# Shifting the keys on GpSimd and summing a dense matrix by nine additions

**Profile.** How to read it: one execution, slowest core, us unless ns; L and a number is a source line. 1 busy time by engine, 2 the same in 40 slices (tenths; PEclk the granted TensorE clock), 3 DMA queues, 4 the chain that set the end, 5 groups by cost and what they waited for, 6 DMA issues and landing times. The chain is left out here.

```text
span 1666.2 us, 24758 instructions
## 1 busy us (share of the span) xinstructions
PE 1423.7 (85%) x8462; PEld 1103.5 (66%) x8463; DVE 1016.5 (61%) x1866; ACT 554.9 (33%) x1276; POOL 199.8 (12%) x324
## 2 busy tenths in 40 slices
PE   4889898999496479718888869999969999999997
PEld 3577776865243245418777755555548998999997
DVE  7688887257511559989999965513244563364264
ACT  4588881003410351014555541310022222232232
POOL 0122220400110000000000005000013412111200
PEclk8899998999799669959999989999989999999999
DMA  6000001133599615001312010100012001000011
GB/s 158 1 0 0 0 0 57 48 110 119 179 368 392 192 48 106 30 1 31 61 31 61 1 67 16 30 1 0 0 41 66 11 20 39 20 20 16 23 47 47
DMA packets 78374, 102.47 MB, mean 62 GB/s; under 512 B 33898, under 2 KB 58599, under 8 KB 77167
## 3 DMA queue, kind: packets, MB, share of 16 engines
q1 hardware_dynamic: 76242, 93.14, 18.6%
q0 software_dynamic: 1280, 6.29, 1.0%
q10 hardware_dynamic: 770, 1.92, 0.4%
HBM read 90.33 MB, written 11.01 MB: 61 GB/s over the span
## 5 line engine op out<-in xcount | busy, mean ns | idle before, releaser
L1564 PE MATMUL ps<-B,gat_room 125*125 125x97 f32 x1600 | 199.2, 282 | 76.2 <-DVE gat_room L1524 76.2
L1564 PEld LDWEIGHTS ps<-B,gat_room 125*125 125x125 f32 x1600 | 186.7, 194 | 89.1 <-DVE gat_room L1524 86.6
L554 PE MATMUL ps<-gat_room,expert_w 125*128 125x250 bf16 x1600 | 182.4, 272 | 21.8 <-ACT expert_w L588 21.8
L554 PEld LDWEIGHTS ps<-gat_room,expert_w 125*128 125x128 bf16 x1600 | 152.9, 98 | 46.0 <-ACT expert_w L588 29.7
L1317 DVE CUSTOM_DVE_ANT_0 g_junk<-g_srow,MN 125x1250 bf16<-125x1250 f32 x90 | 137.9, 1532 | 22.3 <-DMA g_srow<-ald 15.4
L1519 ACT ACTIVATE gat_room<-gat_room,g_scol 125x1250 f32<-125x1250 f32 x80 | 106.9, 1338 | 106.2 <-DVE gat_room L1513 106.2
L588 ACT ACTIVATE expert_w<-expert_w,g_act_edges 125x128 bf16<-125x128 bf16 x400 | 127.7, 390 | 41.0 <-DVE expert_w L513 41.0
L1513 DVE SCALAR_TENSOR_TENSOR gat_room<-g_ab,g_scol 125x1250 f32<-125x1250 f32 x80 | 120.8, 1511 | 5.0 <-PE ps L1564 4.4
L1524 DVE SCALAR_TENSOR_TENSOR gat_room<-gat_room,CT 125x1250 f32<-125x1250 f32 x80 | 116.4, 1455 | 1.4 <-ACT gat_room L1519 1.3
L1506 PE MATMUL ps<-gat_room,A 128*125 128x384 f32 x240 | 80.3, 499 | 0.0
L1506 PE MATMUL ps<-gat_room,B 128*125 128x384 f32 x240 | 79.4, 494 | 0.0
(11 more groups left out here) (366 smaller groups left out, 2840.3 us busy)
## 6 DMA issues: line engine op xcount, KB each, us to landing
expert_w<-in_L_ffn_wi_dram SPq DMA_DIRECT2D x10, 1152.0 KB, 9.9
g_ab<-abd SPq DMA_DIRECT2D x9, 1093.8 KB
arena<-in_L_ffn_wo_dram SPq DMA_DIRECT2D x8, 1152.0 KB, 13.1
gat_room<-in_L_ffn_wi_dram SPq DMA_DIRECT2D x6, 1152.0 KB, 13.2
expert_w<-in_L_ffn_wo_dram SPq DMA_DIRECT2D x6, 1152.0 KB, 13.9
g_srow<-ald SPq DMA_DIRECT2D x9, 546.9 KB
A<-in_L_gnn_W_dram SPq DMA_DIRECT2D x12, 384.0 KB, 5.5
gat_room<-in_L_gnn_W_dram SPq DMA_DIRECT2D x4, 1152.0 KB, 12.2
```

What stands on the lines that cost most here:

```text
L554: last = nc.tensor.matmul(sums[:, off:off + T * WIN], A[:, h, i, g, :], G[:, h, g, :], start=False, stop=True, skip_group_check=True)
L1564: last = nc.tensor.matmul(ps[:NT, bank, at:at + C + 1], P[:, i % PR, t * NT:(t + 1) * NT], hx[:, s, h, :], start=(s == 0 and t % GO == 0), ...
```

**Old kernel.**

| what | before |
|---|---|
| median of 3 runs | 1666.27 us (1663.2 to 1671.33) |
| profiled execution: its time; its span | 1667.39 us; 1666.2 us |
| busy over the span: PE, DVE, ACT, POOL | 1423.7, 1016.5, 554.9, 199.8 us |
| 155 to 205 us, in the windows: PE, DVE, ACT, POOL busy; granted clock | 44.95, 44.28, 40.46, 14.51 us; 1.00 |
| 255 to 305 us, behind them: PE, DVE busy; granted clock | 42.87, 25.74 us; 0.90 |
| the shift of the ramp, L527: runs, first and last start | 50; 48.9 and 253.3 us |
| GpSimd's fetches of `key`, L493: runs, mean | 100, 404 ns (single ones 0.19 or 0.64 us) |
| GpSimd's fetches of `mine`, L491: runs, mean | 100, 214 ns |
| one tile of `hw` (L697, 12 products) from 273.72 us on | 2.85 us |

**Task.**

```python
deg = segment_sum(ew, col, num_segments=n) + 1.0        # col: destination
dinv = rsqrt(deg)
norm = dinv[row] * ew * dinv[col]
agg = segment_sum(norm[:, None] * x[row], col, num_segments=n)
return agg + (dinv * dinv)[:, None] * x + b
```

**Modification.** The ramp of the keys stays where it is; instead GpSimd subtracts the first node of the window from the keys it fetches. For that it copies the first node of the window (`start_col`) at the start of each window and the 8 columns of keys (`key_now`) at the start of each step. VectorE's shift and the two semaphores around it are gone. The table of bounds has two rows, so an engine loads two words and does no division. The sum of the ten tiles is nine additions, each waiting for the one before it, in place of one reduction over a strided view.

```diff
-           "lim_i": sb("lim_i", [1, NWIN + 1], I32)}
+           "lim_i": sb("lim_i", [1, 2, NWIN + 1], I32)}
...
-    nc.vector.memset(lim_i[:, NWIN:], PACK)
-    nc.vector.scalar_tensor_tensor(lim_i[:, 0:NWIN], lim1[:, 1], float(PACK), lim1[:, 0], ALU.mult, ALU.add).then_inc(lims, 1)
+    nc.vector.memset(lim_i[:, 0, NWIN:], 0)
+    nc.vector.memset(lim_i[:, 1, NWIN:], 1)
+    nc.vector.tensor_copy(lim_i[:, :, 0:NWIN], lim1[:, 0:2]).then_inc(lims, 1)
...
-            both = eng.value_load(lim_i[0:1, bass.ds(w, 1)], min_val=0, max_val=NC_E * (PACK + 1))
-            return (eng.snap(both % PACK, min_val=0, max_val=NC_E - 1),
-                    eng.snap(both // PACK, min_val=1, max_val=NC_E))
+            return (eng.value_load(lim_i[0:1, 0, bass.ds(w, 1)], min_val=0, max_val=NC_E - 1),
+                    eng.value_load(lim_i[0:1, 1, bass.ds(w, 1)], min_val=1, max_val=NC_E))
...
+            pool.sem_inc(copied, 4)
...
             def fetch(ch, at):
+                pool.wait_ge(copied, at * 4 + 4)
+                nc.gpsimd.tensor_copy(key_now[:], edge[:, 4, bass.ds(ch, GR)]).then_inc(fetched, 1)
+                pool.wait_ge(fetched, at + 1)
                 for h in range(2):
...
-                    nc.gpsimd.tensor_copy(key[:, h, :, :],
-                                          edge[:, 4, chunks].unsqueeze(2).broadcast_to([EPC, HALF_GR, 2])).then_inc(copied, 1)
+                    nc.gpsimd.tensor_scalar(key[:, h, :, :], key_now[:, h * HALF_GR:(h + 1) * HALF_GR].unsqueeze(2).broadcast_to([EPC, HALF_GR, 2]),
+                                            start_col[:, 0:1], None, ALU.subtract).then_inc(copied, 1)
 
             with pool.Fori(0, NWIN) as w:
+                pool.wait_ge(copied, count(pool, begun) * 4 + 4)
+                nc.gpsimd.tensor_copy(start_col[:], win_start[:, bass.ds(w, 1)]).then_inc(started, 1)
+                pool.wait_ge(started, pool.snap(w + 1, min_val=1, max_val=NWIN))
                 each_window(pool, w, pair, begun, fetch)
...
-                    dve.wait_ge(copied, at * 4 + (2 * h + 2))
+                    dve.wait_ge(copied, at * 4 + (2 * h + 6))
...
-                    if h == 0:
-                        dve.wait_ge(moved, dve.snap(shifts, min_val=0, max_val=NWIN) + 1)
...
-                dve.wait_ge(hot_key, count(dve, begun) * 2)
-                nc.vector.tensor_scalar(key_iota[:], key_iota[:], float(WIN), None, ALU.add).then_inc(moved, 1)
-                dve.reg_add(shifts, shifts, 1)
...
-                    pe.wait_ge(part_deg, 1)
+                    pe.wait_ge(part_deg, T - 1)
...
-            nc.vector.tensor_reduce(S, MT[:].rearrange("p a d -> p d a"), AX.X, ALU.add).then_inc(part_deg, 1)
+            nc.vector.tensor_tensor(S, MT[:, 0, :], MT[:, 1, :], ALU.add).then_inc(part_deg, 1)
+            for t in range(2, T):
+                dve.wait_ge(part_deg, t - 1)
+                nc.vector.tensor_tensor(S, S, MT[:, t, :], ALU.add).then_inc(part_deg, 1)
```

More of the change, by code:

```diff
@@ L249 @@
 HALF_GR, GR = 4, 8
-PACK = 512
 def edge_tables(nc, c, low, slot):
@@ L420, in dense_graph @@
         ident = cst["ident"]
-        lo_iota, key_iota, zero_b, edge, lim_i = (tab[n] for n in ("lo_iota", "key_iota", "zero_b", "edge", "lim_i"))
+        lo_iota, key_iota, zero_b, edge, lim_i, win_start = (tab[n] for n in ("lo_iota", "key_iota", "zero_b", "edge", "lim_i", "win_start"))
+        start_col, key_now = sb("start_col", [EPC, 1]), sb("key_now", [EPC, GR])
         mine = sb("mine", [EPC, 2, 3, HALF_GR, 2], BF16)
@@ L430, in dense_graph @@
             sem("hot_one"), sem("hot_dve"), sem("hot_act"), sem("used"), sem("win_done"), sem("win_out"))
-        copied, copied_act, moved, hot_key = sem("copied"), sem("copied_act"), sem("moved"), sem("hot_key")
+        copied, copied_act, started, fetched = sem("copied"), sem("copied_act"), sem("started"), sem("fetched")
         block = c.enter_context(nc.Block(no_gpsimd_drain=True))
         def limits(eng, w):
-            both = eng.value_load(lim_i[0:1, bass.ds(w, 1)], min_val=0, max_val=NC_E * (PACK + 1))
-            return (eng.snap(both % PACK, min_val=0, max_val=NC_E - 1),
-                    eng.snap(both // PACK, min_val=1, max_val=NC_E))
+            return (eng.value_load(lim_i[0:1, 0, bass.ds(w, 1)], min_val=0, max_val=NC_E - 1),
+                    eng.value_load(lim_i[0:1, 1, bass.ds(w, 1)], min_val=1, max_val=NC_E))
         def counter(eng, name):
@@ L504, in _ @@
             pair = bounds(dve, "bounds_dve")
-            shifts = counter(dve, "shifts")
-            dve.sem_inc(moved, 1)
             def one_hots(ch, at):
                 for h in range(2):
-                    dve.wait_ge(copied, at * 4 + (2 * h + 2))
+                    dve.wait_ge(copied, at * 4 + (2 * h + 6))
                     dve.wait_ge(used, at * 2 + (h + 1))
@@ L514, in one_hots @@
                                             ALU.is_equal).then_inc(hot_one, 1)
-                    if h == 0:
-                        dve.wait_ge(moved, dve.snap(shifts, min_val=0, max_val=NWIN) + 1)
                     nc.vector.tensor_tensor(pairs(G[:, h, :, :]), for_each_chunk(key_iota[:].rearrange("p a w -> p (a w)"), T * WIN // 2),
-                                            pair_for_all(key[:, h], T * WIN // 2), ALU.is_equal).then_inc(hot_key, 1)
+                                            pair_for_all(key[:, h], T * WIN // 2), ALU.is_equal)
                     dve.wait_ge(hot_one, at * 2 + (h + 1))
```

**Effect.** The kernel now needs 0.84% more time.

| what | before | after |
|---|---|---|
| median of 6 runs each | 1665.68 us (1661.77 to 1671.33) | 1680.06 us (1676.05 to 1682.54) |
| ratio, 95% interval | | 1.0084 (1.0064 to 1.0104) |
| profiled execution: its time; its span | 1667.39; 1666.2 us | 1676.05; 1674.8 us |
| the windows, from the first product with zeros (L563) to the last (L565) | 50.9 to 255.3: 204.4 us | 49.1 to 274.7: 225.6 us |
| from there to the first product of the aggregation (L712) | to 303.3: 48.0 us | to 313.3: 38.6 us |

The kernel became slower by 0.84%. The profiled execution of after is the fastest of its six, so its span lies only 8.6 us above that of before; the last three rows and the start (1.8 us earlier) add up to that: -1.8 + 21.2 - 9.4 - 1.4 = 8.6. The change won 9.4 us behind the windows and lost 21.2 us in them.

What follows compares the result with a forecast made beforehand. The prediction put two places on the way to the end: TensorE's wait behind the windows, and the step in them, soon held by a ring. 1666.3 - 9.5 - 6.5 = 1650.3 us; it predicted 1650.5 us, 1642 to 1661.

Steps and rivals of the forecast that it cites:

- the two rows of limits: In each window's loading of limits: claimed to cost or give nothing visible, so no time in the sum.
- The sum by nine additions: Behind the windows: additions take some 13.5 us, end before TensorE comes, its 4.98 us wait goes; 9.5 us gained.
- the clock's part: Behind the windows: without the wait TensorE stays at 2.4 GHz; ones products and next tile gain 2.2 and 2.3 us.
- The step without the shift: In the windows: each 3.99 us step gains 0.07 to 0.2 us, 0.13 at the middle; 50 steps gain 6.5 us.
- the ring: In the windows: TensorE's first half, a semaphore, VectorE's L513 and ScalarE's four products hold a step at 3.8 to 3.9 us.
- The strongest way to the other side: In the windows: GpSimd's new copies and waits lengthen each step 0.35 us, 17.5 us, giving 1674 us; slower by over 0.5%: 0.10.

**Why the prediction was wrong.**

The kernel became slower, 1680.06 us against 1665.68, because each engine now loads two words into registers at each of the 50 windows where it loaded one. Put back to one packed word with everything else of the change kept, the kernel took 1650.75 us: the second load cost 29.3 us by the medians (27 us by the ratios to the kernel before, 1.0084 and 0.9922). The same second load added to the kernel before, with nothing else changed, gave 1695.82 us, 30.1 us more; and the packed word loaded twice, the first value thrown away, gave 1682.38 us, 31.6 us more than with one load. So it is the number of loads, 30/50 = 0.6 us a window, and not the table's shape. Each load line also computes the address of its word from the window's number, and no run separates the two.

The step of the prediction that failed is the sentence that the two rows of limits, and with them the second load, "cost or give nothing visible". It gave no reason: I had no row for it, because register instructions are not counted as busy, and I took what has no row as free. It was a term of the sum left at zero that measured 29 us. The trace of before did hold a hint that work without a row takes time: VectorE stood still for 0.45 us between the shift and the next window. The profile put this down to a GpSimd fetch, the prediction found that fetch not to be needed, and it went on without asking what filled the gap. With the second load added alone the profile calls the same gap issue, 0.46 us. It did not grow, so it is not a load but what else an engine does without rows on its way to the next window; the second load showed as another 0.63 us of issue, ahead of the shift.

Why the load is on the path, as the traces read: it comes at the end of each window, behind the last operation that the engine sends off. One load fits beneath the operations still running; with one, VectorE's shift followed its last multiplications after 0.02 us. Two do not fit. What is left over comes out between the last operation of a window and the first of the next, on VectorE, which TensorE and ScalarE wait for in turn. With VectorE alone brought back to one load the kernel took 1663.23 us, so taking away VectorE's second load alone won back about half of the loss. In that trace TensorE stands in issue in every second window, 0.47 and 0.20 us, and VectorE waits for it; that this is TensorE's own second load is read from the trace and not tested by a run.

Two sections of the Trainium skill bear on this. "Perfetto Trace Analysis", section Sequencer Loop, says that an engine's sequencer pushes an engine instruction into a queue, while a control instruction starts executing in ucode. The trace fits a register load of the second kind with the instructions behind it held until it is through: VectorE's shift moves from 0.02 to 0.63 us behind its last multiplications when a load is added ahead of it. "Runtime: NRT & Kernel Launch", section Instruction fetch mechanics, gives about 200 ns for each register of a TENSOR_LOAD, which its section Terms describes as a load from HBM. These loads come from SBUF, and the measurements decide: about 600 ns for each, its address included. By the page's figure the second load would have been an estimated 50 x 0.2 = 10 us.

The other steps:

- **The sum by nine additions.** Predicted: 13.5 us for the additions, no wait for TensorE, 9.5 us gained, half of it from a clock that no longer falls. The mechanism held: the additions took 13.4 us, the wait of 4.98 us was gone, and in the kernel after the stretch from the last window to the aggregation took 9.4 us less (38.6 against 48.0). But the clock's part was taken for certain and is not. With the additions alone the kernel gained 6.3 us by the medians (ratio 0.9969, interval 0.9953 to 0.9985, which leaves 9.5 us out), and the tile behind the degrees took 4.37 us in that trace, 5.46 with the packed word back and 4.21 with that word loaded twice, against 2.85 at 2.4 GHz, though no wait preceded it.
- **The step without the shift.** Predicted: a ring through TensorE's first half, VectorE's first operation and ScalarE's four products takes over at 3.8 to 3.9 us, and 50 steps gain 6.5 us. That held where the loads did not hide it: with the packed word back the step is 3.84 to 3.90 us, VectorE waits for TensorE, and the windows took 6.6 us less than before. In the kernel as changed the ring never came to bear.
- **The strongest way to the other side.** Named was GpSimd's longer chain, and a time of 1674 us. That branch had the sign right and the cause wrong: with the same chain and one load the step was 3.84 to 3.90 us. GpSimd's fetches did get longer (the subtraction takes 0.73 or 0.31 us where the copy took 0.64 or 0.19, and two copies are new), in time that it had idle.

Predicted 1650.3 us as the sum; the kernel with one load a window took 1650.75. That agreement is partly luck: in its trace the windows gave the 6.6 us forecast (6.5), but the stretch behind them 6.1 us and not 9.5, and an earlier start of the windows and a shorter rest, which the change does not explain, made up the difference. What sank the forecast is the one term without a row. Left open is why the clock fell behind the degrees in three of the five kernels with nine additions and not in the other two, which have the same order of work there.

**What to carry to other kernels.**

Count the register loads in a runtime loop as operations of about half a microsecond that stand in the engine's own line: pack what a loop needs into one word and take it apart with register arithmetic. Here a remainder and a quotient together cost roughly a tenth of a load. When a profile does not record a kind of instruction, price it from the gaps that have no sound releaser, and check a blamed releaser against what the waiting operation really needs. And test a change of three parts by its parts: two were worth 15 us here, and the third cost 29.

**What the runs showed of the hardware.**

- A second load of one word from SBUF to an engine's registers, with the address that it computes, made each window about 0.6 us longer: 27.8, 29.4 and 31.1 us of 50 windows in three pairs of kernels that have one load or two. In the first two pairs the kernel with one load also takes the word apart, in the third both do. It has no row; it shows as issue ahead of the next operation (VectorE 0.63 us where it was 0.02; ScalarE 0.30 to 0.36 us where it was none; GpSimd's whole way round the window 1.44 us with two loads against 0.97 with one, so 0.47 there), or hides behind a releaser that is not the real one. What a load hides beneath running operations is not in these figures.
- The remainder and the quotient by 512 that the packed word needs cost about 0.06 us a window: of two kernels with two loads, the one that also does them has windows of 228.9 us in all against 225.6, 1.19 us of idle on VectorE against 1.14, and 0.36 us of issue on ScalarE against 0.30. The addresses of the two tables differ too, so the price is rough.
- TensorE ran slower behind the ten products with ones (20 records, a single column each) although it had not stood idle ahead of them: the next tile took 4.37 us with the additions alone, 5.46 us with the packed word back and 4.21 us with that word loaded twice, but 2.83 us in the kernel after and with the packed word for VectorE alone; the granted clock of 255 to 305 us was 0.97, 0.93, 0.98, 1.00 and 1.00 in these five, so a part of that stretch ran at 1.2 GHz in the first three. With an idle of 4.98 us ahead of the products, in the kernel before, the tile took 5.16 us.
